# A decoder layer with state-space, slot-attention and spiking parts: attention state updated in halves, new positions of the interleaved work, and a last pass without the head of a next one

### What does this kernel compute?

```python
def reference(x, ctx, ...):
    x = layernorm(x + mamba(x))          # adds x inside as well
    x = layernorm(x + xattn(x, ctx))
    x = layernorm(x + spiking_ffn(x))
    return x

def mamba(x):                            # 512 inner channels, 16 states, 4 taps
    u, z = split(layer_norm(x) @ W_in.T)
    u = silu(causal_conv(u)); dt, B, C = u @ W_x.T ; dt = softplus(dt @ W_dt.T + dt_bias)
    h[t] = exp(dt * A) * h[t-1] + dt * B * u          # a scan over 512 tokens
    y = (sum_n h * C + u * D) * silu(z)
    return x + y @ W_out.T

def xattn(slots, P):                     # three rounds
    k, v = rmsnorm(P) @ Wk.T, rmsnorm(P) @ Wv.T
    for _ in range(3):
        scores = (rmsnorm(slots) @ Wq.T) @ k.T / 16
        attn = softmax(scores, over the slots); attn /= attn.sum(over the context) + eps
        g = attn @ v
        r, z = sigmoid(gates(g, slots))
        n = tanh(W_n g + r * (U_n slots))
        slots = (1 - z) * n + z * slots
    return slots

def spiking_ffn(x):
    y = square(relu(x @ W_fc.T)) @ W_proj.T
    five steps: mem = 0.9 * mem + y - (mem > 1); count (mem > 1)
    return count / 5
```

### What does the change do?

- GpSimd updates the attention state in halves of 512 columns, and each half is squared (ScalarE) and multiplied into the norms (TensorE) as soon as it is there. The gate z is halved first and 1 - z is made from it.
- Softmax: the scores exist in two copies on the two halves of the partitions; the reciprocal of the first copy's sums is taken without waiting for the second copy's.
- All four tables have new positions; the banks of the gates in `drain` are others, without waits for one another.
- The last pass leaves out the head of a next sequence (`NEXT_STEPS`), its stores of B and C and its load of x.
- `drain`: two up products after each round instead of before and inside it, the down products at the end, z times state on VectorE instead of GpSimd, and the table load of ScalarE's exponentials ahead of the meeting.
- `WARM`, the count of warming products in the setup, goes from 36 to 28.

In the tables only VectorE's are given whole, of TensorE's some lines.

```diff
-        WARM = 36
+        WARM = 28
...
+        gate_last = (px[:, 1, :], pb[:, 3, :], pb[:, 0, :], pb[:, 1, :])
+        cand_last = (pb[:, 2, :], px[:, 0, :])
...
-            with eng.Fori(3, BATCH) as i:
+            with eng.Fori(3, BATCH - 1) as i:
                 body(i, True, True, True, True)
+            body(BATCH - 1, True, True, True, True, last=True)
...
-        at("pe", ("head", ("load",), ("ctx", 1), ("ctx", 2), ("ctx", 3), ("norm", 0)), (1, ("gate_h", 0, 0), ("x2t", 0), ("x2t", 1)),
...
-                      (13, ("up", 0, 3), ("gate_h", 1, 0)), (14, ("down", 0, 0), ("colsum", 1), ("gate_h", 1, 1), ("spread", 1)),
-                      (15, ("gate_x", 1, 0), ("down", 0, 1), ("gate_x", 1, 1), ("gate_h", 1, 2), ("gate_h", 1, 3)),
-                      (16, ("down", 0, 2), ("gate_x", 1, 2), ("gate_x", 1, 3)), (17, ("down", 0, 3), ("cand_h", 1, 0), ("cand_h", 1, 1)),
...
-                      (32, ("u", 2), ("u", 3), ("outp", 0), ("outr",)), (33, ("outp", 1)), (34, ("outp", 2), ("xp", 0), ("xp", 1)),
-                      ("end", ("outp", 3), ("xp", 2), ("xp", 3)))
...
-        at("dve", ("start", ("ctx", 0), ("spike", 0), ("spike", 1), ("spike", 2), ("ctx_norm",)), ("head", ("spike", 3), ("spike", 4)),
-                      (("mid", 0), ("spike", 5)), (1, ("score", 0)), (("mid", 3), ("soft", 0)), (3, ("recol", 0)), (("mid", 4), ("zed", 0)),
-                      (4, ("out_stats",), ("renorm", 0)), (5, ("zed", 1)), (("mid", 6), ("out_shift",)), (7, ("zed", 2), ("hold", 0)),
-                      (("mid", 9), ("zed", 3)), (10, ("next_stats",)), (("mid", 11), ("next_shift",)), (13, ("score", 1)), (("mid", 14), ("soft", 1)),
-                      (14, ("recol", 1), ("renorm", 1)), (("mid", 18), ("hold", 1)), (23, ("score", 2), ("soft", 2)), (24, ("recol", 2)),
-                      (("mid", 25), ("renorm", 2)), (25, ("down", 1, 1)), (("mid", 28), ("hold", 2)), (28, ("down", 1, 3)),
-                      (("mid", 32), ("conv", 0, 0)), (32, ("conv", 0, 1)), (("mid", 33), ("conv", 0, 2)),
-                      (33, ("final", 0), ("conv", 2, 0), ("conv", 2, 1), ("conv", 2, 2)), ("end", ("final", 1)))
...
+        at("pe", ("start", ("load",), ("ctx", 1), ("ctx", 2)), (1, ("ctx", 3), ("norm", 0), ("gate_h", 0, 0), ("x2t", 0), ("x2t", 1)),
...
+                      (14, ("down", 0, 0), ("colsum", 1), ("gate_h", 1, 1)), (15, ("spread", 1), ("down", 0, 1)),
+                      (16, ("gate_x", 1, 0), ("gate_x", 1, 1), ("gate_h", 1, 2), ("gate_h", 1, 3), ("gate_x", 1, 2), ("gate_x", 1, 3), ("cand_h", 1, 0)),
...
+                      (33, ("outp", 1)), (34, ("xp", 0)), ("end", ("outp", 2), ("outp", 3), ("xp", 1), ("xp", 2), ("xp", 3)))
...
+        at("dve", ("start", ("spike", 0), ("ctx", 0), ("spike", 1)), ("head", ("ctx_norm",), ("spike", 2), ("spike", 3), ("spike", 4)),
+                      (("mid", 0), ("spike", 5)), (2, ("score", 0)), (("mid", 3), ("soft", 0)), (("mid", 4), ("soft2", 0), ("recol", 0), ("zed", 0)),
+                      (4, ("out_stats",), ("renorm", 0)), (("mid", 5), ("out_shift",)), (5, ("zed", 1)), (7, ("hold", 0)), (("mid", 8), ("zed", 2)),
+                      (("mid", 9), ("zed", 3)), (("mid", 11), ("next_stats",)), (("mid", 12), ("next_shift",)), (("mid", 13), ("score", 1)),
+                      (13, ("soft", 1)), (("mid", 14), ("soft2", 1), ("recol", 1)), (("mid", 15), ("renorm", 1)), (("mid", 18), ("hold", 1)),
+                      (("mid", 23), ("score", 2)), (24, ("soft", 2)), (("mid", 25), ("soft2", 2), ("recol", 2), ("renorm", 2)), (25, ("down", 1, 1)),
+                      (("mid", 28), ("hold", 2)), (28, ("down", 1, 3)), (("mid", 31), ("conv", 0, 0), ("conv", 0, 1)),
+                      (("mid", 33), ("conv", 0, 2), ("conv", 2, 0), ("conv", 2, 1)), (33, ("final", 0), ("final", 1)), (("mid", 34), ("conv", 2, 2)))
...
+        NEXT_STEPS = ("next_stats", "next_shift", "next_norm", "turn", "u", "conv", "silu", "xp")
...
+                if last and kind in NEXT_STEPS:
+                    continue
...
-                    pool.wait_ge(s["n_ready"], ET * (k + 1))
                     pool.wait_ge(s["z_ready"], 2 * k + 2)
-                    pool.tensor_tensor(nn, nn, one_z, ALU.mult).then_inc(s["nz_done"], 1)
-                    pool.wait_ge(s["nz_done"], k + 1)
-                    pool.wait_ge(s["zh_done"], k + 1)
-                    pool.tensor_tensor(hT[:].rearrange("p a t -> p (a t)"), nn, zh, ALU.add).then_inc(s["h_done"], 1)
+                    for j in range(ET):
+                        at = slice(j * L, (j + 1) * L)
+                        pool.wait_ge(s["n_ready"], ET * k + j + 1)
+                        pool.tensor_tensor(nn[:, at], nn[:, at], one_z[:, at], ALU.mult).then_inc(s["nz_done"], 1)
+                        pool.wait_ge(s["nz_done"], ET * k + j + 1)
+                        pool.wait_ge(s["zh_done"], k + 1)
+                        pool.tensor_tensor(hT[:, j], nn[:, at], zh[:, at], ALU.add).then_inc(s["h_done"], 1)
...
-                    if k:
-                        pe.wait_ge(s["h_done"], k)
-                    if mamba and k == TURN + 1:
+                    if mamba and not last and k == TURN + 1:
                         pe.wait_ge(s["xnT_ready"], ET)
-                    pe.wait_ge(s["sq_ready"], k + 1)
-
                     for e in range(ET):
+                        pe.wait_ge(s["sq_ready"], ET * k + e + 1)
...
+                            if last:
+                                pe.wait_ge(s["n_ready"], ET * NI)
+                                pe.wait_ge(s["ypost_done"], DT - 1)
+                                pe.wait_ge(s["unit_read"], reads_before_slot(SLOTS))
+                            else:
+                                pe.wait_ge(s["conv_step"], 2 * (KC - 1))
...
-                def third(k, fill):
+                def third(k):
 
                     norms(k)
                     gate_h(k, 0)
                     gate_h(k, 1)
-                    if k:
-                        fill[0]()
                     colsum(k)
+                    gate_h(k, 2)
+                    spread(k)
+                    gate_h(k, 3)
+                    pe.wait_ge(s["an_done"], k + 1)
+                    for j in range(4):
+                        gate_x(k, j)
                     cand_h(k, 0)
-                    spread(k)
-                    fill[1]()
-                    pe.wait_ge(s["an_done"], k + 1)
-                    gate_x(k, 0)
-                    gate_x(k, 1)
-                    gate_h(k, 2)
-                    gate_x(k, 2)
                     cand_h(k, 1)
-                    gate_h(k, 3)
-                    gate_x(k, 3)
                     cand_x(k, 0)
                     cand_x(k, 1)
-                    fill[2]()
 
                 slot_step("load")
                 slot_step("ctx", 1)
@@ -940,25 +939,34 @@
                     for i2 in range(TT):
                         mm = pe.transpose(pb[:, e, i2 * P:(i2 + 1) * P], x2[:, i2, e * P:(e + 1) * P], ident[:])
                     mm.then_inc(s["x2_full"], 1)
+                slot_step("ctx", 2)
+                slot_step("ctx", 3)
                 pe.wait_ge(s["x2T_ready"], ET)
+                third(0)
                 up(0, 0)
-                slot_step("ctx", 2)
                 up(0, 1)
-                slot_step("ctx", 3)
-                third(0, (lambda: None, lambda: None, lambda: (up(0, 2), up(0, 3))))
-                third(1, (lambda: (up(0, 4), up(0, 5)), lambda: None, lambda: (up(0, 6), up(0, 7))))
-                third(2, (lambda: down(0, 0), lambda: down(0, 1), lambda: (down(0, 2), down(0, 3))))
+                third(1)
+                up(0, 2)
+                up(0, 3)
+                third(2)
+                up(0, 4)
+                up(0, 5)
                 pe.wait_ge(s["q_h"], ET * NI)
                 for i2 in range(TT):
                     for e in range(ET):
                         o = (i2 % 2) * E + e * P
                         mm = pe.transpose(px[:, i2 // 2, o:o + P], hT[:, e, i2 * P:(i2 + 1) * P], ident[:])
                 mm.then_inc(s["q_hT"], 1)
+                up(0, 6)
+                up(0, 7)
+                down(0, 0)
                 pe.wait_ge(s["x2_norm"], TT)
                 for e in range(ET):
                     for i2 in range(TT):
                         mm = pe.transpose(px[:, e, i2 * P:(i2 + 1) * P], x2_last[2][:, i2, e * P:(e + 1) * P], ident[:])
                     mm.then_inc(s["q_x2T"], 1)
+                for i2 in range(1, TT):
+                    down(0, i2)
...
-                    if k:
-                        act.wait_ge(s["h_done"], k)
-                    act.activation(nn, hT[:].rearrange("p a t -> p (a t)"), ACT.Square).then_inc(s["sq_ready"], 1)
+                    for e in range(ET):
+                        if k:
+                            act.wait_ge(s["h_done"], ET * (k - 1) + e + 1)
```

(115 more changed lines are left out.)

61 lines of the change are left out of this document (27 added, 34 removed).

### Where does the old version spend its time?

How to read it: one execution, slowest core, us unless ns; L and a number is a source line. 1 busy time by engine, 2 the same in 40 slices (tenths; PEclk the granted TensorE clock), 3 DMA queues, 4 the chain that set the end, 5 groups by cost and what they waited for, 6 DMA issues and landing times. The chain is left out here.

```text
span 1670.6 us, 16717 instructions
## 1 busy us (share of the span) xinstructions
PE 1375.8 (82%) x5672; PEld 825.9 (49%) x5672; DVE 1311.5 (79%) x1455; ACT 1006.1 (60%) x1576; POOL 874.3 (52%) x432
## 2 busy tenths in 40 slices
PE   5665787787899789897899789897899789888787
PEld 3444444454456445464456445564456445563354
DVE  3999688776988898878988898878988898873335
ACT  5543656547665676747765676748765676744522
POOL 0666266644766366644766266645766366640100
PEclk8776878797999899997999899998999899998998
DMA  6632532306322443306332342306332442300000
GB/s 232 227 126 101 180 126 101 112 30 230 122 103 76 145 161 101 110 31 229 126 113 75 144 160 100 108 31 230 133 105 75 138 167 100 111 28 0 13 0 26
DMA packets 64875, 188.97 MB, mean 113 GB/s; under 512 B 6304, under 2 KB 22560, under 8 KB 64832
## 3 DMA queue, kind: packets, MB, share of 16 engines
q1 hardware_dynamic: 64832, 188.43, 32.6%
HBM read 183.62 MB, written 4.78 MB: 113 GB/s over the span
## 5 line engine op out<-in xcount | busy, mean ns | idle before, releaser
L507 POOL TENSOR_TENSOR reg_a<-reg_a,cb 128x1024 f32<-128x1024 f32 (+1 forms) x256 | 608.3, 2383 | 337.0 <-DVE reg_a L1429 336.5
L1429 DVE TENSOR_TENSOR_SCAN reg_a<-reg_a,pb 128x1024 f32<-128x1024 f32 x256 | 585.0, 2285 | 31.4 <-ACT reg_a L1165 18.0
L1165 ACT ACTIVATE reg_a<-dt,neg_a 128x511 f32<-128x511 f32 x512 | 335.9, 712 | 53.3 <-DVE reg_a L1429 52.8
L802 PE MATMUL py<-ident,reg_a 128*128 128x128 f32 x1984 | 289.8, 296 | 81.7 <-POOL reg_a L507 81.3
L802 PEld LDWEIGHTS py<-ident,reg_a 128*128 128x128 f32 x1984 | 250.9, 154 | 170.3 <-POOL reg_a L507 108.8
L1420 DVE TENSOR_TENSOR pb<-bb,pb 128x1024 f32<-128x1024 f32 x256 | 314.3, 1228 | 21.0 <-DVE reg_a L1429 1.8
L472 POOL TENSOR_TENSOR xs<-xs,hT 128x1024 f32<-128x1024 f32 x24 | 56.7, 2362 | 126.9 <-ACT xs L1083 126.9
L655 PE MATMUL px<-hT,whh 128*128 128x512 f32 x252 | 121.3, 608 | 0.0
L767 PE MATMUL pc<-x2T,w_fc 128*128 128x512 f32 x192 | 100.8, 651 | 14.7 <-ACT reg_m L1090 10.8
L775 PE MATMUL pc<-w_pr,reg_m 128*128 128x256 f32 x384 | 91.5, 384 | 8.6 <-ACT reg_m L1092 8.6
L1075 ACT ACTIVATE xs<-px,half_b 128x512 f32<-128x512 f32 x63 | 41.1, 686 | 80.5 <-PE px L660 67.6
(11 more groups left out here) (269 smaller groups left out, 2430.9 us busy)
## 6 DMA issues: line engine op xcount, KB each, us to landing
bb<-bc_rows SPq DMA_DIRECT2D x256, 512.0 KB, 3.6
cb<-bc_rows SPq DMA_DIRECT2D x64, 512.0 KB, 6.4
xin<-x_in SPq DMA_DIRECT2D x9, 512.0 KB, 3.4
xs<-x_in SPq DMA_DIRECT2D x8, 512.0 KB, 3.3
x_out<-reg_m SPq DMA_DIRECT2D x5, 512.0 KB, 3.5
w_in<-w_inT_in SPq DMA_DIRECT2D x1, 1024.0 KB, 8.2
w_fc<-w_fcT_in SPq DMA_DIRECT2D x1, 1024.0 KB, 10.9
w_pr<-w_prT_in SPq DMA_DIRECT2D x1, 1024.0 KB, 13.1
```

The source lines that it names most:

```text
L507: pool.tensor_tensor(h[:, g % HR, 0:n], h[:, g % HR, 0:n], cb[:, 2 * q:2 * q + n], ALU.mult).then_inc(s["hc_done"], 1)
L802: mm = pe.matmul(py[:, cols_], h[:, g % HR, j, cols_], ident[:], is_transpose=True, start=(q == 0 and j == 0 and i2 == 0), stop=(q == PAIR ...
L1165: ins = act.activation(d_a[:, g % DR, j, 1:], dt[:, c, 1:], ACT.Exp, scale=neg_a[:, c * NS + n + j:c * NS + n + j + 1])
L1429: dve.tensor_tensor_scan(h2[:, g % HR], d_a2[:, g % DR], pb[:, 1:3, :].rearrange("p a t -> p (a t)"), 0.0, ALU.mult, ALU.add).then_inc(s[" ...
```

### What were the times without the change?

| | before |
|---|---|
| median of three runs | 1673.68 us (1673.11 to 1678.13) |
| the profiled execution's own time | 1672.55 us |
| span of the profile | 1670.6 us, mean granted TensorE clock 0.90 |
| busy over the span | PE 1375.8, DVE 1311.5, ACT 1006.1, POOL 874.3 us |
| last pass, 1315 to 1502 us | PE busy 162.68, DVE 158.73, ACT 124.41, POOL 111.70 us of 187; granted clock 0.95 |

### What was expected?

VectorE was taken to set the pace in the passes, with TensorE nearly as full. Passes 17, last pass 8 and end 15 sum to 40 us off 1673.7, giving 1634 us, range 1612 to 1657 us.

### Did it help?

The edit saved 5.4% of the run time.

The changed kernel takes 1583.4 us (median of four runs, 1578.58 to 1585.65) against 1673.39 us (four runs of the kernel before): the ratio is 0.9456, 95% interval 0.9425 to 0.9487. The forecast was 1634 us, within 1612 to 1657 us. The direction was right, the size was not: 90 us came off where 40 were forecast.

The account below looks back on a forecast made before the run.

Parts of the forecast that it names:

- 17 for shorter passes: Seven passes with attention: each could lose 7.9 us of VectorE waiting; a third, 2.5 us a pass, was counted, 17 us.
- 8 for the head that the last pass leaves out: Last pass: the next head's convolution between last scan and adding of y goes; 8 of 9 us counted.
- 15 for the end: End, 169 us with TensorE busy for 131 us: filled standstills and about 2 us more take off about 15 us.
- The step that failed: Seven attention passes: scans put between softmax steps save a third of 7.9 us, 2.5 us a pass.
- The cost that was named: Attention passes: GpSimd gets twelve short operations for six long ones; no size of its own was given.
- The two waits I took as the prize: VectorE in the last pass: 4.10 us for one round's spread sums, 3.78 us for the exponentials; scans go between.
- two standstills of 3.6 us and one of 5.9 us: TensorE in the end: up products cover 3.6 us in two rounds, 7 us; up and down products fill 5.9 us.
- about 2 us for the product of z and the state and for the table load: End: state product taken off GpSimd and table load ahead of the meeting give about 2 us.
- The rival, TensorE's attention work ahead of the scan's sums: Seven passes: VectorE waits 6 us more in each, 42 against 23 us gained, about 1692 us; chance of slower 0.03.
- The stated range: Whole kernel: 1612 to 1657 us, from no gain in the passes up to the whole 7.9 us in five.

### Why the forecast named the right side and the wrong size

The forecast took 40 us off: 17 for shorter passes, 8 for the head that the last pass leaves out, 15 for the end. The kernel lost 90 us. In the two traces (93.8 us apart) passes 0 to 6 gave 49.0 us, the last pass 14.9, the end 27.3 and the setup 2.6.

**The main cause: in the full passes the halved state and the split softmax pay together with the new positions.** A full pass fell from 188.0 to 180.2 us. With the new positions but state and softmax whole it was 185.9 us, with the halves and the split at the old positions 186.6 us. The two alone give 2.1 and 1.4 us; together they give 7.8 us, so 4.3 us come from their joint action. Over passes 3 to 6 it is the same: 749.1 us before, 740.9 and 744.3 us with one of the two, 718.3 us with both. At the new positions, making state and softmax whole again costs 39.5 us of the whole kernel (1622.9 against 1583.4 us). The smaller edits (the order in which z is made, the table load ahead of the meeting) were in both of the single runs and were not separated.

The joint action is not in the early passes. In pass 1, which has attention but no feed-forward work, the new positions alone gave 2.8 us (188.3 to 185.5), the halves and the split alone 7.3 us (181.0), both together 7.7 us (180.6). In passes 0 to 2 together the two alone gave 8.8 and 10.7 us and both 18.2 us. So in these traces the two parts hang together only in the passes that also hold feed-forward work; each early pass is seen once per trace.

VectorE's waits in a full pass show it too: 24.6 us before, 22.9 with halves and split alone, 19.2 with positions alone, 13.6 with all: 1.7 and 5.4 us less alone, 11.0 us less together. I read this so: a half that is ready sooner is worth nothing where the step that uses it stands behind something else in the engine's order, and a step moved forward is worth nothing where its data is not there. This is argued; no run moved a single step to show it.

A second part is busy time and not waiting. VectorE multiplies by C once in a pass, behind the last scan. With the whole update GpSimd is still at its own products by then; with the halves it has caught up and waits for VectorE. Before, at the end of the last pass:

```profile
1476.39 2.35 POOL L479 TENSOR_TENSOR hT<-xs 128x1024 f32<-128x1024 f32 x1
1478.70 6.36 POOL L507 TENSOR_TENSOR reg_a<-reg_a,cb 128x1024 f32<-128x1024 f32 x3
...
1481.68 2.24 DVE L1442 TENSOR_TENSOR reg_a<-reg_a,cb 128x512 f32<-128x512 f32 x1
```

and after, in a full pass:

```profile
1064.81 0.69 DVE L1455 TENSOR_TENSOR reg_a<-reg_a,cb 128x512 f32<-128x512 f32 x1
...
1059.65 4.68 POOL L517 TENSOR_TENSOR reg_a<-reg_a,cb 128x1024 f32<-128x1024 f32 x2
1064.85 1.77 POOL L517 TENSOR_TENSOR reg_a<-reg_a,cb 128x512 f32<-128x512 f32 x1 [0.52 <-DVE reg_a L1442]
```

In a full pass this product took 2.24 us before, 2.35 us with the state whole at the new positions, and 0.69 us with the halves at either positions. At the old positions these 1.5 us are all that halves and split gave a full pass: VectorE's time without work, with small gaps that the view of waits leaves out, stayed where it was (28.9 us against 28.8). At the new positions the product is 1.7 of the 3.2 us that the halves gave.

**The step that failed: 2.5 us a pass for positions, nothing for the halves.** The forecast took two waits of VectorE, 4.10 and 3.78 us, counted a third of them, and came to 17 us for seven passes. It entered the halved update only as more GpSimd operations, a cost, and the split softmax not at all. Passes 0 to 6 lost 49.0 us (18.2 and 30.8), and the last one part of its 14.9. The cost that was named was there, 1.1 us a pass of GpSimd's busy time (111.9 against 110.8 us with the state whole), but the halves took 3.2 us off the pass. As a price of the positions alone the 2.5 us came close (2.1 us), in part by luck: the waits fell by 5.4 us and VectorE's busy time rose by 3.4 us, for a reason that the forecast did not have (the next paragraph).

**The two waits I took as the prize were not the prize.** With the softmax steps of the second and third round put back, the third round's reciprocal waited 4.25 us again, the full pass took 181.9 us instead of 180.2, and the kernel took the same time (1583.4 us), as pass 1 was 4.5 us shorter. The new places of these steps let two of a pass's four products of dt and u start while GpSimd is in a product, 2.3 to 2.4 us instead of 0.67, and that gave 3.4 us of the gain back.

**The end: 27.4 us where 15 were forecast.** The mechanism was right: with the old end put back alone the kernel took 1610.8 us, and the rounds stood for 11.4 us again. The size was off in two ways. I counted two standstills of 3.6 us and one of 5.9 us. I also took about 2 us for the product of z and the state and for the table load. Measured from the end of the last scaling of x, TensorE stands 15.3 us in the end instead of 35.2 (166.5 less 131.3 us busy), 19.9 us less. The three rounds before, and after:

```profile
1522.10:1619.30 97.20, 85.16 (x268) 40.98 (x268) 32.94 (x60) 43.84 (x64) 8.46 (x5) 0.96 0.02 6
...
1449.50:1516.30 66.80, 66.80 (x206) 28.51 (x207) 30.84 (x65) 43.37 (x64) 0.70 (x1) 1.00 0.03 8
```

(The changed rounds hold fewer products, as others now run behind them.) In the rounds 12.0 us of standing are gone, where 7 were counted: the smaller waits inside a round, at its gates and its softmax, are filled as well. Some 3 us lie ahead of the rounds and 5 behind them. And the same 422 products take 7.5 us less, 123.8 instead of 131.3, a term that the forecast did not have; with the old end put back they took 133.5 us. The granted clock shows why. Before the standstill of 3.6 us of the kernel before, in it, and behind it:

```profile
1545.50:1547.20 1.70, 1.70 (x5) 0.42 (x3) 1.02 (x1) 1.64 (x4) 1.62 (x1) 1.00 0.00 0
1547.30:1550.80 3.50, 0.00 (x0) 0.00 (x0) 3.17 (x4) 3.47 (x6) 0.64 (x1) 1.00 0.22 75
1550.90:1554.40 3.50, 3.50 (x9) 0.72 (x9) 0.00 (x0) 0.44 (x1) 0.00 (x0) 0.52 0.02 7
```

The last but two column is the clock: 1.00 (2.4 GHz) before the standstill and 0.52, nearly all at 1.2 GHz, in the 3.5 us of work behind it. The norm products there take 1.00 to 1.11 us. At the same place of the changed kernel TensorE has not stood, and they take 0.59 to 0.64 us:

```profile
1490.40:1494.00 3.60, 3.60 (x11) 1.41 (x10) 2.76 (x6) 3.53 (x5) 0.00 (x0) 1.00 0.00 0
1494.10:1497.60 3.50, 3.50 (x12) 1.21 (x11) 0.28 (x1) 1.31 (x2) 0.00 (x0) 1.00 0.00 0
```

By these rows a standstill of 3.6 us cost its own length and, as an estimate, some 1.7 us behind it (half of 3.5 us of work at half the clock). With the old end put back the same place shows a standstill of 3.60 us and a clock of 0.50 in the 4.7 us behind it. Over the whole three rounds the granted clock went from 0.96 to 1.00, in the part behind them from 0.83 to 0.95.

**The last pass without a next head: 3 to 7 us where 8 were forecast.** Against its own full passes the last one was 7.4 us shorter in the trace of the changed kernel and 3.0 to 5.4 us in five others at the new positions. At the old positions it was 12.8 us shorter (186.6 against 173.8 us). The forecast counted 8 of the 9 us between the last scan and y; VectorE stood 3.37 us for y in the place of that work.

**The rival, TensorE's attention work ahead of the scan's sums, did not come.** The forecast priced it at 6 us more waiting in each pass. VectorE's wait for these sums at the end of a full pass was 0.7 us instead of 0.5, and TensorE's busy time fell from 163.6 to 157.4 us, at a granted clock of 0.97 instead of 0.94.

**The stated range.** By the forecast's own terms no gain in the passes gives 1651 us (1673.7 less 8 and 15), not the 1657 us at which the range ended. This does not touch the outcome.

What stays open: which of the moved steps take up the halves. No single position was shown to do it, and putting back the softmax steps of two rounds did not change the time. The setup's 2.6 us, for which the forecast had no term, were not tested either.

### What carries over to other kernels?

Where a change splits a step in two and also moves its users, don't price the parts apart: ask of each half who uses it and where that user stands in its engine's order, then price both together. In this kernel the parts did not add up in the full passes (2.1 and 1.4 us alone, 7.8 us together) and did in the first ones. Look at the work behind a long standstill of TensorE, too: here it ran at a clock of 0.52 behind 3.6 us of standing, so filling the gap was worth more than its length. And before counting a wait of VectorE as gain, look at what would run in its place, and what GpSimd does at that moment.

### What did the runs show of the hardware?

In these traces a product of VectorE with both operands in SBUF that starts while GpSimd is in a product ends only about 0.55 us behind it: dt times u (128x512) took 0.67 to 0.69 us twice in a pass, and 2.43 and 2.32 us in the same pass where GpSimd was in a product of its own (2.35 and 2.37 us). The timeline of the changed kernel:

```profile
988.91 2.35 POOL L517 TENSOR_TENSOR reg_a<-reg_a,cb 128x1024 f32<-128x1024 f32 x1 [1.74 <-DVE reg_a L1442]
989.38 2.43 DVE L1423 TENSOR_TENSOR pb<-dt,u 128x512 f32<-128x512 f32 x1
991.91 1.23 DVE L1433 TENSOR_TENSOR pb<-bb,pb 128x1024 f32<-128x1024 f32 x1
```

VectorE's one multiplication by C in a pass, behind the last scan, shows the same: 2.24 us in the kernel before, 0.69 us in the changed one, where GpSimd had finished its own sooner. The product of B (bb and pb), with one operand in PSUM, took 1.21 to 1.23 us in all its 256 executions, in either kernel. The Trainium skill says this under "SBUF — State Buffer", in "Who interferes with whom": an instruction of VectorE with two SBUF inputs contends with one of GpSimd that reads SBUF, as its second input comes through the read interface that the two share, and the shared port pair is an exclusive lock. This case's trace agrees, with 2.43 against 0.67 us. The profile counts such time as busy and not as a wait, so it is missing from any sum of waits: VectorE's busy time rose by 2.9 us a full pass, with 3.4 us more for dt times u and 1.5 us less for the product with C.
